# Differential attention with an expert layer on one core: keys fetched a head ahead in four pieces, and each tile's accumulating transfer cut in two

## The chip, the core and the metric

The kernel runs on one core of one Trainium2 chip. The metric is the device time of one launch in microseconds (us), lower is better. Three runs of the kernel before gave 5014.39, 5021.3 and 5032.56 us, so 5021.3 us is the median.

## What is computed

x is [2, 2048, 512]. It is layer-normed, and the output is x plus an attention and plus a mixture of experts, both of the normed x:

```
q1,k1,q2,k2,v = heads(xn @ w.T)                    # 16 heads of 32, f32
a = softmax(q1 k1 / sqrt(32)) - lam[h] * softmax(q2 k2 / sqrt(32))
attn = (a @ v) @ o_w.T
ffn  = shared(xn) * sigmoid(xn @ Wse) + sum over top 4 of 32 experts (cap 64)
out  = x + attn + ffn
```

There are 2 batches x 16 heads = 32 (batch, head) pairs, here called heads, and for each one two score matrices of 2048 x 2048. The difference of the two softmaxes is formed before it is multiplied by v.

## The kernel before

Five stages follow one another: `project` (normalise, route, q/k/v to DRAM), `attend`, `shared`, `experts`, `finish`. The change is in `attend` alone, which fills the span from about 530 to 3827 us.

**Tiles.** `attend` goes through 32 heads; a head has 4 blocks (`i`) of 4 tiles (`t`), a tile is 128 query rows, so there are 512 tiles. For a tile, `half` (L613) makes four pieces of scores in PSUM (matrix 1 and 2, 1024 keys each); VectorE's `lift` (L735) takes each of them to SBUF, negated, and finds the row extremum; ScalarE's `exp` (L704) makes the exponentials of 2048 keys in place, with their sum. So p[t][0] and p[t][1], [128, 2048] f32 each, hold the two numerators.

**Joining the two.** GpSimd's `scale` (L800) works out the coefficient -lam * sum1 / sum2 of each row (L805, L808), multiplies p[t][1] by it in two instructions (L811: columns 512 to 2047, L812: columns 0 to 511), and adds it to p[t][0] in two ways: columns 512 to 2047 by an accumulating DMA from SBUF to SBUF that it issues itself (L815, 768 KB, semaphore `summed[t]`), and columns 0 to 511 by an add of its own (L817, semaphore `joined`). GpSimd does this in order, tile after tile.

**The rest.** TensorE turns p[t][0] in four groups of 512 columns (`turn`, L628): group 0 waits for `joined`, group 1 for `summed[t]`; groups 2 and 3 have no wait of their own on the sum, as they come after group 1. ScalarE and VectorE copy each group from PSUM (L701, L754), and `meet` (L645) multiplies by v.

**Order.** Each engine runs a fixed order. TensorE's `step(i, t)` (L667) is half 0, turn 0, half 1, turn 1, half 2, part of a meet, turn 2, half 3, turn 3, where the halves are those of the tile of this step and the turns those of the tile three steps back (TURN = 3). A meet of a pair of tiles begins five steps after its first tile (MEET = 5). A wait in `turn` therefore holds up the next scores too, and with them VectorE. The score PSUM has two buffers, p has four tiles.

**Loads.** SyncE's queue (`loads`, L564) refills q[t] for the next block once the scores of tile t of the block before are made: four transfers of 32 KB per tile. In the iteration that loads the queries of a head's first block it issues, ahead of the queries of tile 0, the whole keys of that head, four transfers of 512 KB (L574; 32 partitions with one row of 16 KB each) into the other half of the double buffer `k`. The values of a head (256 KB, [128, 16, 32], L584) are issued with the last tile of its second block, once the meets of the head before are over (`av_done`). `results` (L590) stores 32 KB every second tile. All transfers, GpSimd's too, share the core's 16 DMA engines.

Of the kernel before, what the change touches and what calls it, by code (L numbers as in the profile page):

```python
# [5 lines left out]
ALU = mybir.AluOpType  # L6
ACT = mybir.ActivationFunctionType
F32 = mybir.dt.float32
# [59 lines left out]
def stand(eng, passed):  # L68


    eng.sem_inc(passed, 1)
# [433 lines left out]
def attend(nc, qd, kd, vd, lam, od):  # L505
# [4 lines left out]
    with ExitStack() as ctx:  # L510
# [26 lines left out]
        scores, lifted, expd, coefs, scaled, joined = map(sem, ("scores", "lifted", "expd", "coefs", "scaled", "joined"))  # L537
        recipd = sem("recipd")
        summed = [sem(f"summed{t}") for t in range(TPB)]
        turned, read_dve, read_act, av_done, o_read, folded, o_ready, kept = map(  # L540
            sem, ("turned", "read_dve", "read_act", "av_done", "o_read", "folded", "o_ready", "kept"))
        o_slot = [sem(f"o_slot{j}") for j in range(2)]
# [18 lines left out]

        @block.sync
        def _(sp):
            def loads(g, c, new_head=None, v_head=None):  # L564

                i = g * BPB + c
                for t in range(TPB):
                    if not isinstance(i, int) or i:
                        sp.wait_ge(scores, i * 16 - 16 + 4 * t + 4)
                    if t == 0 and new_head is not None:  # L570
                        for part in range(2):
                            for dup in range(2):
                                r = part * 64 + dup * DH
                                sp.dma_start(k[r:r + DH, bass.ds(new_head % 2, 1), :, :].bitcast(F32).rearrange("p o m t -> p (o m) t"),  # L574
                                             kd[part, bass.ds(new_head * DH, DH), :, :]).then_inc(k_in, 16)
                    for dup in range(2):
                        for part in range(2):
                            r = dup * 64 + part * DH
                            sp.dma_start(q[t][r:r + DH, :, :].bitcast(F32),
                                         qd[part, bass.ds(g * DH, DH), :, bass.ds(c * BLK + t * P, P)]).then_inc(q_in[t], 16)  # L580
                    if t == 3 and v_head is not None:
                        if not isinstance(v_head, int) or v_head:
                            sp.wait_ge(av_done, v_head * (S // P // 2))
                        sp.dma_start(v[:, :, :], vd[bass.ds(v_head, 1), :, :, :].rearrange("o p t d -> (o p) t d")).then_inc(v_in, 16)  # L584
                    if t % 2:
                        done = tile_of(i, t, TPB + LEAVE)
                        if done:
                            results(done[0], done[1] // 2)

            def results(i, j):  # L590
                sp.wait_ge(o_ready, i * 2 + j + 1)
                stand(sp, passed)
                dst = od[bass.ds(i // (H * BPB), 1), bass.ds(i % BPB, 1), 2 * j:2 * j + 2, :, bass.ds((i // BPB) % H, 1), :]
                sp.dma_start(dst.rearrange("b c t p h d -> (b c h p) t d"), o_out[j][:, :, :])\
                  .then_inc(o_slot[j], 16)

            sp.dma_start(lamb[:, :], lam.broadcast_to([P, H])).then_inc(lam_in, 16)
            loads(0, 0, new_head=0, v_head=0)
            for c in range(1, BPB):
                loads(0, c)  # L600
            with sp.Fori(1, HEADS) as g:
                loads(g, 0, new_head=g)
                loads(g, 1, v_head=g)
                with sp.Fori(2, BPB) as c:
                    loads(g, c)
            for n in range(PAIRS - 5, PAIRS):
                results(n // 2, n % 2)
            for j in range(2):
                sp.wait_ge(o_slot[j], ITERS * 16 + 16)

        @block.tensor
        def _(pe):
            def half(i, t, n):  # L613

                if n == 0:
                    pe.wait_ge(q_in[t], i * 64 + 64)
                    if t == 0:
                        pe.wait_ge(k_in, (i // BPB) * 64 + 64)
                if not isinstance(i, int) or i or t or n >= 2:
                    pe.wait_ge(lifted, i * 16 + 4 * t + n - 1)  # L620
                for c in range(2):
                    at = (n % 2) * HALF + c * 512
                    last = pe.matmul(p_s[n % 2][:, c * 512:(c + 1) * 512], q[t][:, n // 2, :],  # L623
                                     k[:, bass.ds((i // BPB) % 2, 1), n // 2, at:at + 512].rearrange("p o t -> p (o t)"),
                                     start=True, stop=True)
                last.then_inc(scores, 1)

            def turn(i, t, n):  # L628

                if n == 0:
                    pe.wait_ge(joined, i * 4 + t + 1)
                elif n == 1:
                    pe.wait_ge(summed[t], i * 16 + 16)
                if n >= 2:
                    pe.wait_ge(*reads(i, t, n - 2))
                elif not isinstance(i, int) or i or t:
                    pe.wait_ge(*reads(*((i, t - 1) if t else (i - 1, TPB - 1)), n + 2))
                for c in range(4):  # L640
                    at = (4 * n + c) * P
                    last = pe.transpose(p_t[n % 2][:, c, :], p[t][0][:, at:at + P], ident[:, :])  # L642
                last.then_inc(turned, 1)

            def meet(i, j, n):  # L645

                if n == 0:
                    pe.wait_ge(o_read, i * 2 + j + 1)
                    pe.wait_ge(v_in, (i // BPB) * 16 + 16)
                    pe.wait_ge(*reads(i, 2 * j + 1, 3))  # L650
                    pe.wait_ge(*reads(i, 2 * j, 0))
                for c in range(4):
                    last = pe.matmul(p_o[c * DH:(c + 1) * DH, :], v[:, 4 * n + c, :], aT[j][:, 4 * n + c, :],  # L653
                                     start=(n == 0), stop=(n == 3), tile_position=(0, c * DH))
                if n == 3:
                    last.then_inc(av_done, 1)

            def fold_o(i, j):

                pe.wait_ge(o_read, i * 2 + j + 2)  # L660
                if not isinstance(i, int) or i or j:
                    pe.wait_ge(o_ready, i * 2 + j)
                for c in range(2):
                    last = pe.matmul(p_f[:, c, :], o_sb[:, c * P:(c + 1) * P], fold[:, :], start=True, stop=True)
                last.then_inc(folded, 1)

            def step(i, t):  # L667
                here, old, meets, met, left = (tile_of(i, t, b) for b in (0, TURN, MEET, MET, LEAVE))
                if here:
                    half(i, t, 0)  # L670
                if old:
                    turn(*old, 0)
                if here:
                    half(i, t, 1)
                if old:
                    turn(*old, 1)
                if here:
                    half(i, t, 2)
                if t % 2 and meets:
                    meet(meets[0], meets[1] // 2, 0)  # L680
# [12 lines left out]

            pe.wait_ge(consts, 2)
            run(pe, step)
# [89 lines left out]
        def _(pool):  # L785
# [14 lines left out]
            def scale(i, h, t):  # L800
# [7 lines left out]
                pool.tensor_tensor(coef[:, t:t + 1], coef1[:, :], recip[:, t:t + 1], ALU.mult).then_inc(coefs, 1)  # L808
                pool.wait_ge(coefs, 2 * n + 2)
                stand(pool, passed)  # L810
                pool.tensor_scalar(p[t][1][:, SENT:S], p[t][1][:, SENT:S], coef[:, t:t + 1], 1.0, ALU.mult, ALU.mult).then_inc(scaled, 1)  # L811
                pool.tensor_scalar(p[t][1][:, 0:SENT], p[t][1][:, 0:SENT], coef[:, t:t + 1], 1.0, ALU.mult, ALU.mult).then_inc(scaled, 1)  # L812
                pool.wait_ge(scaled, 2 * n + 1)
                stand(pool, passed)
                pool.dma_start(p[t][0][:, SENT:S], p[t][1][:, SENT:S], accum_op=ALU.add).then_inc(summed[t], 16)  # L815
                pool.wait_ge(scaled, 2 * n + 2)
                pool.tensor_tensor(p[t][0][:, 0:SENT], p[t][0][:, 0:SENT], p[t][1][:, 0:SENT], ALU.add).then_inc(joined, 1)  # L817

            with pool.Fori(0, B) as b:
# [586 lines left out]
```

## Time and profile before

| | |
|---|---|
| median of 3 runs | 5021.3 us |
| the profiled execution: its time / its span | 5021.96 us / 5020.3 us |
| granted TensorE clock, mean | 0.957 |
| busy share of the span | PE 88%, PEld 66%, DVE 69%, ACT 66%, POOL 52% |
| DMA queue of GpSimd / of SyncE, share of 16 engines | 41.9% / 25.9% |
| packets | 492334; under 512 B 131315 |
| accumulating transfers (L815) | 512 of 768 KB, 6.0 us from issue to landing |

A busy share is taken over the whole span, in which stages with different limits follow one another, so it does not say what bounds the attention. For that the profile is read by stretches of the attention alone: how much each engine is busy in a tile, and which wait ends last where none of them is.

### The profile page before, as it was taken

What the parts mean: (1) busy time and instruction counts of PE and PEld (TensorE: products, weight loads), DVE (VectorE), ACT (ScalarE), POOL (GpSimd) and SP (SyncE); (2) the same over time, 40 slices, a digit from 0 to 9 for tenths busy, and PEclk for the clock granted to TensorE, in tenths of its full rate; (3) what the DMA queues carried; (4) which work ended last, traced back from release to release, by engine and by line L of the source; (5) the groups of instructions that cost most, each with busy time, mean ns of one, the idle gap of its engine ahead of it and who ended that gap; (6) DMA issues with size and microseconds to landing.
All of it is one profiled execution on the core that took longest, in us unless ns stands there. A gap on an engine that the chain in (4) does not pass through costs nothing. (4 is left out here: it accounts for less than half of the span.)

```text
span 5020.3 us, 109641 instructions
## 1 busy us (share of the span) xinstructions
PE 4440.9 (88%) x31568; PEld 3292.6 (66%) x31568; DVE 3460.5 (69%) x7046; ACT 3292.6 (66%) x4730; POOL 2618.2 (52%) x3291
## 2 busy tenths in 40 slices
PE   8999788888888888888888888888887999999998
PEld 6888555555555555555555555555556999998776
DVE  4443689998899989998999889998996222321115
ACT  3333688898888888898989888888985211211111
POOL 3222477777777767776777777776773000000110
PEclk9999899999999999999999999999999999998999
DMA  8665688888788888888888878888886010003977
GB/s 279 204 202 197 148 170 167 170 168 178 162 170 167 173 168 168 170 171 174 165 170 170 178 162 170 167 175 167 168 170 152 28 38 36 30 34 132 283 221 277
DMA packets 492334, 815.48 MB, mean 162 GB/s; under 512 B 131315, under 2 KB 339187, under 8 KB 486144
## 3 DMA queue, kind: packets, MB, share of 16 engines
q0 software_dynamic: 89984, 423.99, 41.9%
q1 hardware_dynamic: 381184, 365.72, 25.9%
q10 hardware_dynamic: 21120, 25.17, 1.5%
q8 instruction: 27, 0.44, 0.0%
q14 instruction: 19, 0.16, 0.0%
HBM read 281.50 MB, written 160.71 MB: 88 GB/s over the span
## 5 line engine op out<-in xcount | busy, mean ns | idle before, releaser
L710 ACT ACTIVATE attend_p<-attend_p,attend_nmax 128x2048 f32<-128x2048 f32 x1024 | 2064.5, 2016 | 114.9 <-DVE attend_p L744 114.0
L642 PE MATMUL attend_p_t<-attend_ident,attend_p 128*128 128x128 f32 x8192 | 1314.3, 284 | 476.2 <-ACT attend_aT L701 239.7
L642 PEld LDWEIGHTS attend_p_t<-attend_ident,attend_p 128*128 128x128 f32 x8192 | 960.3, 143 | 1059.6 <-issue 482.1
L623 PE MATMUL attend_p_s<-attend_k,attend_q 128*128 (+1 forms) x4096 | 1491.5, 446 | 25.2 <-DMA attend_q<-qd 21.7
L744 DVE TENSOR_SCALAR_CACHE_REDUCE attend_p<-attend_p_s 128x1024 f32<-128x1024 f32 x1024 | 1244.6, 1215 | 263.5 <-PE attend_p_s L623 263.4
L744 DVE TENSOR_SCALAR_CACHE_REDUCE attend_p<-attend_p_s,attend_low 128x1024 f32<-128x1024 f32 x1024 | 1310.4, 1280 | 106.0 <-PE attend_p_s L623 72.7
L701 ACT ACTIVATE attend_aT<-attend_p_t 128x512 f32<-128x512 f32 x1536 | 866.4, 599 | 288.5 <-PE attend_p_t L642 288.5
L811 POOL TENSOR_SCALAR attend_p<-attend_p,attend_coef 128x1536 f32<-128x1536 f32 x512 | 794.5, 1552 | 107.7 <-POOL attend_coef L808 107.7
L817 POOL TENSOR_TENSOR attend_p<-attend_p 128x512 f32<-128x512 f32 x512 | 807.5, 1577 | 0.0
L623 PEld LDWEIGHTS attend_p_s<-attend_k,attend_q 128*128 128x128 f32 x4096 | 635.8, 195 | 69.6 <-issue 27.4
L653 PE MATMUL attend_p_o<-attend_aT,attend_v 128*32 128x256 f32 x8192 | 574.9, 400 | 1.0 <-ACT attend_o_sb L728 1.0
L815 POOL DMA_DIRECT2D attend_p<-attend_p x512 | 441.7, 863 | 10.1 <-POOL attend_p L812 5.1
L653 PEld LDWEIGHTS attend_p_o<-attend_aT,attend_v 128*32 128x32 f32 x8192 | 219.4, 112 | 290.0 <-issue 163.8
L1073 POOL MEMSET experts_ident<- 128x128 f32 x1 | 0.2, 209 | 766.4 <-POOLq L830 766.4
L805 POOL TENSOR_TENSOR attend_coef<-attend_sums,attend_lamb 128x1 f32<-128x1 f32 x512 | 100.0, 195 | 560.0 <-ACT attend_p L710 559.7
L754 DVE COPY attend_aT<-attend_p_t 128x512 f32<-128x512 f32 x512 | 351.3, 686 | 2.6 <-PE attend_p_t L642 2.6
L812 POOL TENSOR_SCALAR attend_p<-attend_p,attend_coef 128x512 f32<-128x512 f32 x512 | 351.4, 686 | 0.0
L989 DVE SCALAR_TENSOR_TENSOR shared_gg<-shared_th,shared_p_g 128x256 f32<-128x256 f32 x176 | 74.1, 421 | 389.3 <-ACT shared_th L953 389.3
L953 ACT ACTIVATE shared_th<-shared_p_g 128x256 f32<-128x256 f32 x176 | 67.6, 384 | 335.1 <-PE shared_p_g L65 335.1
L214 POOL DMA_INDIRECT xe<-project_xn,project_idx x128 | 124.9, 975 | 310.3 <-DVE project_idx L441 273.7
L334 ACT ACTIVATE project_both<-project_p_proj 128x512 fp32r<-128x512 f32 x128 | 76.4, 598 | 276.7 <-PE project_p_proj L65 273.9
L63 PE MATMUL shared_p_g<-shared_sxT,shared_wg_hi 128*128 128x256 f32 x704 | 198.9, 283 | 18.7 <-DMA shared_sxT<-xnt_d 11.6
(167 smaller groups left out, 6335.6 us busy)
## 6 DMA issues: line engine op xcount, KB each, us to landing
attend_p<-attend_p POOLq DMA_DIRECT2D x512, 768.0 KB, 6.0
attend_k<-kd SPq DMA_DIRECT2D x128, 512.0 KB, 8.2
attend_q<-qd SPq DMA_DIRECT2D x2048, 32.0 KB, 2.5
qd<-project_both SPq DMA_DIRECT2D x64, 512.0 KB, 2.9
kd<-project_both SPq DMA_DIRECT2D x64, 512.0 KB, 2.8
experts_ewg<-in_wge SPq DMA_DIRECT2D x32, 704.0 KB, 6.0
experts_ewu<-in_wue SPq DMA_DIRECT2D x32, 704.0 KB, 7.6
shared_sxT<-xnt_d SPq DMA_DIRECT2D x16, 1024.0 KB, 4.8
```

The costliest lines, as they stand in the source:

```text
L63: pe.matmul(out, a[0], b[0], start=first, stop=False)
L623: last = pe.matmul(p_s[n % 2][:, c * 512:(c + 1) * 512], q[t][:, n // 2, :], k[:, bass.ds((i // BPB) % 2, 1), n // 2, at:at + 512].rearran ...
L642: last = pe.transpose(p_t[n % 2][:, c, :], p[t][0][:, at:at + P], ident[:, :])
L653: last = pe.matmul(p_o[c * DH:(c + 1) * DH, :], v[:, 4 * n + c, :], aT[j][:, 4 * n + c, :], start=(n == 0), stop=(n == 3), tile_position=( ...
L701: act.activation(aT[t // 2][:, 4 * n:4 * n + 4, (t % 2) * P:(t % 2 + 1) * P], p_t[n % 2][:, :, :], ACT.Copy)\
L710: act.activation(p[t][m][:, :], p[t][m][:, :], ACT.Exp, bias=nmax[:, t, m:m + 1], scale=-1.0, accum_out=sums[:, t, m:m + 1]).then_inc(expd, 1)
L744: dve.tensor_scalar(p[t][m][:, at:at + HALF], p_s[n % 2][:, :], -1.0, low[:, t, m:m + 1] if n % 2 else HUGE, ALU.mult, ALU.min, accum_out= ...
L754: dve.tensor_copy(aT[ot // 2][:, 0:4, (ot % 2) * P:(ot % 2 + 1) * P], p_t[0][:, :, :]).then_inc(read_dve, 1)
L811: pool.tensor_scalar(p[t][1][:, SENT:S], p[t][1][:, SENT:S], coef[:, t:t + 1], 1.0, ALU.mult, ALU.mult).then_inc(scaled, 1)
L812: pool.tensor_scalar(p[t][1][:, 0:SENT], p[t][1][:, 0:SENT], coef[:, t:t + 1], 1.0, ALU.mult, ALU.mult).then_inc(scaled, 1)
L815: pool.dma_start(p[t][0][:, SENT:S], p[t][1][:, SENT:S], accum_op=ALU.add).then_inc(summed[t], 16)
L817: pool.tensor_tensor(p[t][0][:, 0:SENT], p[t][0][:, 0:SENT], p[t][1][:, 0:SENT], ALU.add).then_inc(joined, 1)
```

## The change

The keys of head g + 1 are issued while the first block of head g is worked on (in the call that loads the queries of its second block), one quarter after the queries of each of the four tiles. The first head's keys are issued ahead of the loop, and the last head is taken out of the loop since nothing follows it. The values are loaded at the same place as before, with both sides of the transfer written as [128, 512], so that each partition is one run of 2 KB.

GpSimd scales p[t][1] in two equal halves. The accumulating transfer is cut: columns 512 to 1023 (256 KB, `summed[t]`) and columns 1024 to 2047 (512 KB, new semaphores `summed_far[t]`), both issued ahead of the add L817. The second waits for the second scale. On TensorE turn 1 waits for the first transfer, and turn 2 now waits for the second.

```diff
+            def load_k(head, part, dup):
+                r = part * 64 + dup * DH
+                sp.dma_start(k[r:r + DH, bass.ds(head % 2, 1), :, :]...,
+                             kd[part, bass.ds(head * DH, DH), :, :]).then_inc(k_in, 16)
...
-                    if t == 0 and new_head is not None:
-                        for part in range(2):
-                            for dup in range(2):
-                                ...
                     for dup in range(2):
                         for part in range(2):
                             ...   # the queries of the tile
+                    if next_head is not None:
+                        load_k(next_head, t // 2, t % 2)
                     if t == 3 and v_head is not None:
                         ...
-                        sp.dma_start(v[:, :, :], vd[...].rearrange("o p t d -> (o p) t d")).then_inc(v_in, 16)
+                        sp.dma_start(v[:, :, :].rearrange("p t d -> p (t d)"),
+                                     vd[...].rearrange("o p t d -> (o p) (t d)")).then_inc(v_in, 16)
...
-            with sp.Fori(1, HEADS) as g:
-                loads(g, 0, new_head=g)
-                loads(g, 1, v_head=g)
+            with sp.Fori(1, HEADS - 1) as g:
+                loads(g, 0)
+                loads(g, 1, next_head=g + 1, v_head=g)
...
                 elif n == 1:
                     pe.wait_ge(summed[t], i * 16 + 16)
+                elif n == 2:
+                    pe.wait_ge(summed_far[t], i * 16 + 16)
...
-                pool.tensor_scalar(p[t][1][:, SENT:S], ...).then_inc(scaled, 1)
-                pool.tensor_scalar(p[t][1][:, 0:SENT], ...).then_inc(scaled, 1)
+                pool.tensor_scalar(p[t][1][:, 0:HALF], ...).then_inc(scaled, 1)
+                pool.tensor_scalar(p[t][1][:, HALF:S], ...).then_inc(scaled, 1)
                 pool.wait_ge(scaled, 2 * n + 1)
                 stand(pool, passed)
-                pool.dma_start(p[t][0][:, SENT:S], p[t][1][:, SENT:S], accum_op=ALU.add).then_inc(summed[t], 16)
+                pool.dma_start(p[t][0][:, SENT:HALF], p[t][1][:, SENT:HALF], accum_op=ALU.add).then_inc(summed[t], 16)
                 pool.wait_ge(scaled, 2 * n + 2)
+                stand(pool, passed)
+                pool.dma_start(p[t][0][:, HALF:S], p[t][1][:, HALF:S], accum_op=ALU.add).then_inc(summed_far[t], 16)
                 pool.tensor_tensor(p[t][0][:, 0:SENT], ...).then_inc(joined, 1)
```

SENT is 512, HALF 1024, S 2048.

## Rows read from the trace of the kernel before

**Rows 1.** Windows: length, busy us and instructions per engine, granted clock, DMA share, GB/s
```profile
519.00:3830.00 3311.00, 2803.04 (x21534) 1884.05 (x21532) 2906.20 (x5632) 2893.41 (x3843) 2426.97 (x3081) 0.95 0.81 168
1951.40:2053.70 102.30, 87.52 (x674) 58.65 (x673) 90.80 (x177) 90.31 (x121) 75.81 (x97) 0.95 0.82 169
1985.40:2053.70 68.30, 62.88 (x503) 42.54 (x504) 66.84 (x131) 66.36 (x89) 55.77 (x72) 1.00 0.80 165
```

**Rows 2.** Waits, 570 to 3800 us: who for whom, total us, times, longest
```profile
POOL attend_coef L805 <- ACT attend_p L710: 538.5, 493, 10.5
...
PE attend_p_t L642 <- DMA attend_p<-attend_p: 234.6, 36, 8.6
```

**Rows 3.** Timeline at two head changes: start, length, engine, instruction, idle before
```profile
1951.37 2.02 SPq L574 DMA_DIRECT2D attend_k<-kd  x4
...
1952.65 0.85 POOL L815 DMA_DIRECT2D attend_p<-attend_p  x1
...
1966.85 1.11 PE L642 MATMUL attend_p_t<-attend_ident,attend_p 128*128 128x128 f32 x4 [7.26 <-DMA attend_p<-attend_p]
...
2053.67 2.01 SPq L574 DMA_DIRECT2D attend_k<-kd  x4
```

**Rows 4.** Windows around the first of them, columns as in rows 1
```profile
1951.37:1959.59 8.22, 7.12 (x53) 4.59 (x52) 8.11 (x15) 8.22 (x13) 6.96 (x10) 1.00 1.05 228
1959.59:1966.85 7.26, 0.01 (x1) 0.01 (x1) 2.06 (x6) 1.29 (x2) 5.91 (x7) 0.72 0.99 207
1966.85:1972.60 5.75, 5.75 (x30) 3.53 (x31) 1.23 (x2) 3.18 (x4) 0.00 (x0) 0.50 1.05 214
```

**Rows 5.** Timeline of POOL, two starts of L805 eight tiles apart
```profile
1999.95 0.19 POOL L805 TENSOR_TENSOR attend_coef<-attend_sums,attend_lamb 128x1 f32<-128x1 f32 x1 [0.64 <-ACT attend_p L710]
...
2046.29 0.19 POOL L805 TENSOR_TENSOR attend_coef<-attend_sums,attend_lamb 128x1 f32<-128x1 f32 x1 [0.64 <-ACT attend_p L710]
```

**Rows 6.** Timeline of one tile's sum on POOL and its turns 0, 1, 2
```profile
2002.91 0.87 POOL L815 DMA_DIRECT2D attend_p<-attend_p  x1
...
2003.53 1.59 POOL L817 TENSOR_TENSOR attend_p<-attend_p 128x512 f32<-128x512 f32 x1
...
2008.83 0.66 PE L642 MATMUL attend_p_t<-attend_ident,attend_p 128*128 128x128 f32 x4 [0.83 <-ACT attend_aT L701]
...
2009.79 0.60 PE L642 MATMUL attend_p_t<-attend_ident,attend_p 128*128 128x128 f32 x4
...
2011.79 0.66 PE L642 MATMUL attend_p_t<-attend_ident,attend_p 128*128 128x128 f32 x4
```

**Rows 7.** DMA issues: xcount, KB each, median us from issue to landing
```profile
attend_p<-attend_p POOLq DMA_DIRECT2D x512, 768.0 KB, 6.0
...
attend_q<-qd SPq DMA_DIRECT2D x2048, 32.0 KB, 2.5
...
attend_v<-vd SPq DMA_DIRECT2D x32, 256.0 KB, 3.8
```

**Rows 8.** Costliest groups: line, engine, shapes, count, busy us, mean ns, idle before
```profile
L811 POOL TENSOR_SCALAR attend_p<-attend_p,attend_coef 128x1536 f32<-128x1536 f32 x512 | 794.5, 1552 | 107.7 <-POOL attend_coef L808 107.7
...
L815 POOL DMA_DIRECT2D attend_p<-attend_p x512 | 441.7, 863 | 10.1 <-POOL attend_p L812 5.1
...
L812 POOL TENSOR_SCALAR attend_p<-attend_p,attend_coef 128x512 f32<-128x512 f32 x512 | 351.4, 686 | 0.0
```

**Rows 9.** Timeline of POOL, two tiles in a row without a wait for ACT
```profile
1283.55 0.49 POOL L805 TENSOR_TENSOR attend_coef<-attend_sums,attend_lamb 128x1 f32<-128x1 f32 x1
...
1288.65 0.46 POOL L805 TENSOR_TENSOR attend_coef<-attend_sums,attend_lamb 128x1 f32<-128x1 f32 x1
```

**Rows 10.** Line L1087 (expert stage), accumulating indirect DMAs of POOL: ns min, median, max
```profile
L1087 POOL DMA_INDIRECT acc<-experts_ye,experts_tok x32: 1410/1417/1526, 4630.8 to 4893.2; - x32
```

**Rows 11.** Timeline: values issued on SP's queue, first meet that reads them
```profile
2006.25 0.37 SPq L584 DMA_DIRECT2D attend_v<-vd  x1
...
2010.79 1.07 PE L653 MATMUL attend_p_o<-attend_aT,attend_v 128*32 128x256 f32 x16
```

More of the change, by code:

```diff
@@ L539, in attend @@
         summed = [sem(f"summed{t}") for t in range(TPB)]
+        summed_far = [sem(f"summed_far{t}") for t in range(TPB)]
         turned, read_dve, read_act, av_done, o_read, folded, o_ready, kept = map(
@@ L563, in _, with loads @@
         def _(sp):
-            def loads(g, c, new_head=None, v_head=None):
+            def load_k(head, part, dup):
+                r = part * 64 + dup * DH
+                sp.dma_start(k[r:r + DH, bass.ds(head % 2, 1), :, :].bitcast(F32).rearrange("p o m t -> p (o m) t"),
+                             kd[part, bass.ds(head * DH, DH), :, :]).then_inc(k_in, 16)
+            def loads(g, c, next_head=None, v_head=None):
                 i = g * BPB + c
@@ L569, in loads @@
                         sp.wait_ge(scores, i * 16 - 16 + 4 * t + 4)
-                    if t == 0 and new_head is not None:
-                        for part in range(2):
-                            for dup in range(2):
-                                r = part * 64 + dup * DH
-                                sp.dma_start(k[r:r + DH, bass.ds(new_head % 2, 1), :, :].bitcast(F32).rearrange("p o m t -> p (o m) t"),
-                                             kd[part, bass.ds(new_head * DH, DH), :, :]).then_inc(k_in, 16)
                     for dup in range(2):
@@ L583, in loads @@
                             sp.wait_ge(av_done, v_head * (S // P // 2))
-                        sp.dma_start(v[:, :, :], vd[bass.ds(v_head, 1), :, :, :].rearrange("o p t d -> (o p) t d")).then_inc(v_in, 16)
+                        sp.dma_start(v[:, :, :].rearrange("p t d -> p (t d)"),
+                                     vd[bass.ds(v_head, 1), :, :, :].rearrange("o p t d -> (o p) (t d)")).then_inc(v_in, 16)
                     if t % 2:
@@ L597, in _ @@
             sp.dma_start(lamb[:, :], lam.broadcast_to([P, H])).then_inc(lam_in, 16)
-            loads(0, 0, new_head=0, v_head=0)
-            for c in range(1, BPB):
+            for n in range(4):
+                load_k(0, n // 2, n % 2)
+            loads(0, 0, v_head=0)
+            loads(0, 1, next_head=1)
+            for c in range(2, BPB):
                 loads(0, c)
-            with sp.Fori(1, HEADS) as g:
-                loads(g, 0, new_head=g)
-                loads(g, 1, v_head=g)
+            with sp.Fori(1, HEADS - 1) as g:
+                loads(g, 0)
+                loads(g, 1, next_head=g + 1, v_head=g)
                 with sp.Fori(2, BPB) as c:
                     loads(g, c)
+            loads(HEADS - 1, 0)
+            loads(HEADS - 1, 1, v_head=HEADS - 1)
+            for c in range(2, BPB):
+                loads(HEADS - 1, c)
             for n in range(PAIRS - 5, PAIRS):
@@ L810, in scale @@
                 stand(pool, passed)
-                pool.tensor_scalar(p[t][1][:, SENT:S], p[t][1][:, SENT:S], coef[:, t:t + 1], 1.0, ALU.mult, ALU.mult).then_inc(scaled, 1)
-                pool.tensor_scalar(p[t][1][:, 0:SENT], p[t][1][:, 0:SENT], coef[:, t:t + 1], 1.0, ALU.mult, ALU.mult).then_inc(scaled, 1)
+                pool.tensor_scalar(p[t][1][:, 0:HALF], p[t][1][:, 0:HALF], coef[:, t:t + 1], 1.0, ALU.mult, ALU.mult).then_inc(scaled, 1)
+                pool.tensor_scalar(p[t][1][:, HALF:S], p[t][1][:, HALF:S], coef[:, t:t + 1], 1.0, ALU.mult, ALU.mult).then_inc(scaled, 1)
                 pool.wait_ge(scaled, 2 * n + 1)
                 stand(pool, passed)
-                pool.dma_start(p[t][0][:, SENT:S], p[t][1][:, SENT:S], accum_op=ALU.add).then_inc(summed[t], 16)
+                pool.dma_start(p[t][0][:, SENT:HALF], p[t][1][:, SENT:HALF], accum_op=ALU.add).then_inc(summed[t], 16)
                 pool.wait_ge(scaled, 2 * n + 2)
+                stand(pool, passed)
+                pool.dma_start(p[t][0][:, HALF:S], p[t][1][:, HALF:S], accum_op=ALU.add).then_inc(summed_far[t], 16)
                 pool.tensor_tensor(p[t][0][:, 0:SENT], p[t][0][:, 0:SENT], p[t][1][:, 0:SENT], ALU.add).then_inc(joined, 1)
```

## The prediction

> **What bounds the kernel now.** I read the windows first, then the waits, then the timeline where the longest wait stands. Over the attention VectorE is busy 2906 of 3311 us, 88% [rows 1], which is no bound yet. But between two head changes, in a stretch of 68.3 us, VectorE is busy 66.8 and ScalarE 66.4 us, 98 and 97% [rows 1]: there a tile costs what these two need. Eight tiles take 2046.29 - 1999.95 = 46.3 us [rows 5], so 5.79 us each, or 92.6 us for a head's 16. A head really takes 2053.67 - 1951.37 = 102.3 us [rows 3]. So 9.7 us per head are lost at one place, and there are 31 such places: 300 us.
>
> The waits name it: TensorE waited 36 times, 234.6 us in all, for the accumulating transfer [rows 2]. The timeline shows why. At 1951.37 the queue of SyncE issues four key transfers, 2 MB. At 1952.65 GpSimd issues a tile's accumulating transfer, and the turn that needs it starts at 1966.85, after 7.26 us of idle TensorE [rows 3]. That is 14.2 us after the issue, where the median landing is 6.0 [rows 7]. The 16 DMA engines are full in all three windows, share 0.99 to 1.05 [rows 4]. The other 2.4 of the 9.7 us come behind the stall: the granted clock is 1.00 ahead of it, 0.72 while TensorE idles and 0.50 (1.2 of 2.4 GHz) in the 5.75 us after [rows 4].
>
> How much DMA work is the keys? A stretch without them has a share of 0.80 over 68.3 us or 11.8 tiles, 4.6 us of all 16 engines per tile; a whole head has 0.82 x 102.3 = 83.9 us, 16 x 4.6 = 73.9 of it for tiles [rows 1]. The keys are the other 10 us, 2.5 us per piece.
>
> **The change part by part.**
>
> Keys moved. The old place loses its burst: minus 9.7 us at 31 heads, 300 us, and the slow clock goes with the stall. At the new place, four tiles in a row carry 2.5 us more each. Their DMA work is 4.6 + 2.5 = 7.1 us per tile against a tile's 5.8 to 6.0, so a backlog of 1.1 to 1.3 us per tile builds up, 4.4 to 5.2 in four; I take 4.6. The pieces have almost three blocks of time before their head begins, so the keys themselves are never late. SyncE's queue issues one more transfer of some 0.5 us, as four take 2.02 [rows 3], in four tiles of 16, beside slack: nothing.
>
> The accumulating transfer in two. Now one landing serves turn 1. In a plain tile it is issued at 2002.91, lands 6.0 later, and turn 1 starts at 2009.79, 6.9 after the issue: 0.9 us of slack, and that is why the keys hurt so much [rows 6, 7]. Afterwards turn 1 needs 256 KB only, and turn 2, at 2011.79 or 8.9 after the first issue, needs the other 512 KB. The work is the same, the second issue is up to 0.9 later, so the far part lands 6.0 to 6.9 after the first issue, with 2.0 to 2.9 us of slack. Of the 4.6 us backlog some 2.2 remain as a stall per head, in the order half 3, turn 3, next half 0 behind turn 2, so VectorE sees it. The wait instruction itself is free on TensorE.
>
> GpSimd's work. The two scales cost 1552 + 686 = 2238 ns; two of 1024 columns, on the line through these two points, cost the same [rows 8]. New is a second issue. What it costs decides the case, since it comes 512 times. From below: the add starts 2003.53 - 2002.91 = 0.62 us after the issue [rows 6], so at least 0.62. Its own duration is 0.863 [rows 8]. From above: an accumulating issue of the indirect kind takes 1.417 [rows 10]. I take 0.86, the row of the same operation: the add seems to start earlier because its record begins while the issue is still being worked on.
>
> The Trainium skill, GPSIMD Engine Reference, section 3 (Performance versus the Vector engine), gives 4497 ns for a tensor_tensor add of 2048 f32 elements. As an estimate, a quarter of that is 1.1 us plus dispatch, where this trace records 1.59 for the 512-element add [rows 6]: the missing part would be the wait behind the issue, and so speaks for 0.86 and against 0.62. No run here shows the add alone.
>
> GpSimd's loop without any wait for others is seen once: L805 at 1283.55 and again at 1288.65, 5.10 us [rows 9]. So far it hid in the 5.79: GpSimd waited for ScalarE 493 times [rows 2]. With 0.86 more it needs 5.96 us per tile and becomes the bound of the plain tile, 0.17 more than the 5.79 of now. `joined` comes 0.86 later; it was there at 2005.12 for a turn 0 at 2008.83, 3.7 us of slack [rows 6], so latency costs nothing, only the rate does.
>
> Do the two losses add? No: while TensorE stalls for 2.2 us, GpSimd, which can be behind by up to some 2.6 us (8.9 less a landing of 6.3) before turn 2 is late, catches up, and in a head it falls behind by 16 x 0.17 = 2.7. The larger of the two counts, and I add 0.6 us per head for what doesn't overlap, between 0 and the whole 2.2.
>
> Values. A partition's 2 KB are one run where there were 16 of 128 B. They are issued at 2006.25, land 3.8 later [rows 7], and are first read at 2010.79 [rows 11]: 0.7 us of slack. A piece of keys now stands ahead of them on the same queue, up to 2.5 us of work. Fewer packets give back some of it. Between 0 and 1.8 us per head, inside the 0.6 above, as GpSimd catches up in that stall too.
>
> **The sum.** Before: 511 x 5.79 + 31 x 9.7 = 2959 + 301 = 3260. After: 511 x 5.96 + 31 x 0.6 = 3046 + 19 = 3065, that is 195 us less. The profiled execution took 5022.0 us with a span of 5020.3, and stood 0.7 us above the median of the runs, which moves nothing: 5022 - 195 = 4827 us.
>
> **The rivals.**
>
> Second issue nearly free (0.62): 5.10 + 0.62 = 5.72 stays under 5.79, VectorE remains the bound, and the 2.2 us stall counts in full: 31 x (9.7 - 2.2) = 232 less, 4790. The start of the add speaks for it, the durations against. If the keys hide wholly too, all 301 go: 4721.
>
> The pieces hurt as the burst did: each piece is served ahead of the sums, as the burst was (nothing landed for 14.2 us), and the far part, a transfer of its own, brings its own latency of some 2 us; a 32 KB transfer takes 2.5 us to land [rows 7], so most of that doesn't depend on size. Then the slack of turn 2 is used up and 4.6 + 2 = 6.6 us per head are stalled: 99.2 us per head instead of 102.3, 96 less in 31 heads, 4926. The Trainium skill, DMA: Bandwidth & Descriptors, section on the anatomy of a DMA, has a fixed 2.0 us and bytes at 436 GB/s per transfer; by it, as an estimate, the two parts cost 2.6 and 3.2 us and one of 768 KB 3.8. This trace has 6.0 for the latter, with no sign of how two would overlap.
>
> Slower: GpSimd's issue has a fixed part that is paid again and waits for the first one's rings. From 0.62 to 1.42 it is bounded by rows only; at 3260 / 511 = 6.38 us per tile, so from 1.28 per issue on, the gain is gone. At 1.42 a tile costs 6.52: 511 x 6.52 = 3332, 72 more, 5094. For it: no row shows two accumulating issues back to back. Against it: 512 issues took 0.863 with little scatter.
>
> **How the numbers follow.** Forecast (GpSimd the bound at about 5.96) 0.55, by itself 4790 to 4880; cheap issue 0.15; all hidden 0.04; pieces hurt 0.15; slower by the issue 0.09; no net change 0.02. The range 4765 to 4925 holds the first two and most of the fourth. About 0.3% (15 us) is what a measurement of this kernel can tell from none. Faster 0.88, same 0.03, slower 0.09.
>
> **What would show it.** At a head change no idle of TensorE before turn 1 and a clock of 1.00; a head near 96 us. L815 and the new issue back to back, starts 0.86 apart (0.62: first rival). L805 almost without a wait for ScalarE and starts 5.96 apart; VectorE at 95% in plain tiles. Waits for the transfer at turn 2, in the tiles that carry key pieces, a few us per head; 6 or more: second rival. Waits for the values at L653 would show the values late. I am wrong if GpSimd still idles between tiles, or if its period is over 6.2.

## The result, and the profile after

The changed kernel takes 4973.3 us (median of 4 runs, 4969.7 to 4984.6) against 5018.8 us (the median of 4 runs of the kernel before): ratio 0.9909, 95% interval 0.9883 to 0.9934. It is 45 us faster, 0.9%, which is small but clear of the interval; 195 us were forecast, and the time lies above the range. Its profiled execution took 4969.7 us.

The rate was met. The timeline of GpSimd in plain tiles of the kernel after (start, length, engine, line, operation; starts in us):

```profile
2039.03 0.85 POOL L827 DMA_DIRECT2D attend_p<-attend_p  x1
2039.66 1.09 POOL L830 DMA_DIRECT2D attend_p<-attend_p  x1
2040.22 1.84 POOL L831 TENSOR_TENSOR attend_p<-attend_p 128x512 f32<-128x512 f32 x1
2041.47 0.73 POOL L817 TENSOR_TENSOR attend_coef<-attend_sums,attend_lamb 128x1 f32<-128x1 f32 x1
...
2044.94 0.86 POOL L827 DMA_DIRECT2D attend_p<-attend_p  x1
```

The issue L827 comes every 2044.94 - 2039.03 = 5.91 us, and the tile's first instruction L817 starts without any idle time ahead of it, where it waited 0.64 us for ScalarE before [rows 5]. Each record begins while the one ahead is still at work: the second issue starts 0.63 after the first and is recorded with 1.09 us, the add after it with 1.84 where it had 1.59 [rows 6]. The loop went from 5.10 [rows 9], which was seen once, to 5.92 us (the median over 511 tiles), so the second issue costs 0.82 us.

The waits of the kernel after, 570 to 3800 us (who for whom, total us, times, longest):

```profile
POOL attend_coef L817 <- ACT attend_p L722: 121.1, 44, 5.4
...
PE attend_p_t L654 <- DMA attend_p<-attend_p: 113.2, 122, 3.5
...
PE attend_p_o L665 <- DMA attend_v<-vd: 89.8, 30, 3.8
```

GpSimd waited for ScalarE 493 times before and now 44 times. TensorE's wait for the sums fell from 234.6 [rows 2] to 113.2 us. The third row is new: in 30 heads TensorE waits 3.0 us for the values. The timeline of that place in one head:

```profile
2082.39 0.76 SPq L567 DMA_DIRECT2D attend_k<-kd  x1
2083.94 0.36 SPq L586 DMA_DIRECT2D attend_v<-vd  x1
...
2088.42 0.73 PE L633 MATMUL attend_p_s<-attend_k,attend_q 128*128 x2
2091.58 1.93 PE L665 MATMUL attend_p_o<-attend_aT,attend_v 128*32 128x256 f32 x16 [2.43 <-DMA attend_v<-vd]
```

The fourth key piece is issued at 2082.39, the values 1.55 us behind it on the same queue. They are needed at about 2089 and there at 2091.6, 7.6 us after their issue, where 3.8 was usual [rows 7]. The trace also has the start of every DMA packet (a packet is one contiguous run that a DMA engine moves). In this head the first packet of the fourth piece starts at 2085.3, 2.9 us after the issue, and the last at 2088.0; the packets of the values start only behind it, at 2088.2, and the last ends at 2091.1. The windows (busy us and instructions of PE, PEld, DVE, ACT, POOL; clock; DMA share; GB/s) show what follows, and the last row is a stretch of plain tiles:

```profile
2085.70:2089.10 3.40, 3.36 (x19) 2.21 (x17) 3.17 (x6) 3.38 (x6) 3.40 (x4) 1.00 1.01 218
2089.10:2091.60 2.50, 0.07 (x4) 0.03 (x4) 2.27 (x5) 2.13 (x4) 1.76 (x4) 0.92 1.08 242
2091.60:2094.80 3.20, 3.20 (x24) 1.93 (x24) 0.00 (x0) 0.90 (x3) 3.20 (x5) 0.53 1.12 218
...
2010.00:2060.00 50.00, 45.89 (x371) 31.12 (x370) 49.04 (x97) 48.28 (x64) 47.01 (x60) 1.00 0.84 158
```

The DMA engines are full through the first three, and the granted clock falls to 0.53 after the idle time, as it fell to 0.50 behind the burst [rows 4]: in these 3.2 us VectorE doesn't run at all. In plain tiles GpSimd is busy 94% of the time; it was 82% [rows 1]. VectorE is busy 98% as before, so its share doesn't show that it has stopped being the bound.

The DMA issues after (count, KB, median us to landing) have both halves, which land 3.5 and 5.7 us after their own issues; the second issue comes 0.63 us behind the first, so the far half lands 6.3 us after the first:

```profile
attend_p<-attend_p POOLq DMA_DIRECT2D x512, 512.0 KB, 5.7
attend_p<-attend_p POOLq DMA_DIRECT2D x512, 256.0 KB, 3.5
attend_k<-kd SPq DMA_DIRECT2D x128, 512.0 KB, 7.0
```

### The profile page after: what moved, and what is told of

The parts are those of the page before. It is cut to its first block and busy times, and to the rows that moved or that the text cites. A ratio compares the mean times of both kernels' runs of the same rounds, so it can differ in the third digit from the quotient of the medians.

```text
span 4968.1 us, 111081 instructions
## 1 busy us (share of the span) xinstructions
PE 4447.3 (90%) x31568; PEld 3299.5 (66%) x31568; DVE 3458.8 (70%) x7046; ACT 3311.5 (67%) x4730; POOL 3036.0 (61%) x3803
## 3 DMA queue, kind: packets, MB, share of 16 engines
q1 hardware_dynamic: 381184, 365.72, 26.0%
## 5 line engine op out<-in xcount | busy, mean ns | idle before, releaser
L654 PE MATMUL attend_p_t<-attend_ident,attend_p 128*128 128x128 f32 x8192 | 1300.8, 282 | 318.6 <-ACT attend_aT L713 194.7
L831 POOL TENSOR_TENSOR attend_p<-attend_p 128x512 f32<-128x512 f32 x512 | 944.5, 1845 | 0.0
L665 PE MATMUL attend_p_o<-attend_aT,attend_v 128*32 128x256 f32 x8192 | 567.8, 396 | 90.8 <-DMA attend_v<-vd 89.8
L823 POOL TENSOR_SCALAR attend_p<-attend_p,attend_coef 128x1024 f32<-128x1024 f32 x512 | 572.6, 1118 | 107.7 <-POOL attend_coef L820 107.7
L830 POOL DMA_DIRECT2D attend_p<-attend_p x512 | 565.4, 1104 | 15.6 <-issue 15.6
L824 POOL TENSOR_SCALAR attend_p<-attend_p,attend_coef 128x1024 f32<-128x1024 f32 x512 | 570.6, 1114 | 0.0
L1087 POOL MEMSET experts_ident<- 128x128 f32 x1 | 0.2, 209 | 764.9 <-POOLq L844 764.9
L827 POOL DMA_DIRECT2D attend_p<-attend_p x512 | 438.7, 857 | 1.6 <-POOL attend_p L824 1.0
L817 POOL TENSOR_TENSOR attend_coef<-attend_sums,attend_lamb 128x1 f32<-128x1 f32 x512 | 321.9, 629 | 141.9 <-ACT attend_p L722 141.3
```

Source lines behind the costliest of these rows:

```text
L823: pool.tensor_scalar(p[t][1][:, 0:HALF], p[t][1][:, 0:HALF], coef[:, t:t + 1], 1.0, ALU.mult, ALU.mult).then_inc(scaled, 1)
L824: pool.tensor_scalar(p[t][1][:, HALF:S], p[t][1][:, HALF:S], coef[:, t:t + 1], 1.0, ALU.mult, ALU.mult).then_inc(scaled, 1)
L827: pool.dma_start(p[t][0][:, SENT:HALF], p[t][1][:, SENT:HALF], accum_op=ALU.add).then_inc(summed[t], 16)
L830: pool.dma_start(p[t][0][:, HALF:S], p[t][1][:, HALF:S], accum_op=ALU.add).then_inc(summed_far[t], 16)
```

## The experiments

"A head" below is the distance of GpSimd's add L817 (its line moves with the edits) from the one 16 tiles on, the mean over the trace's heads without the first; "plain" is the median from one tile to the next. Every fourth tile takes longer (5.98 us), so 16 tiles of a stretch without key transfers take 92.5 us where VectorE and ScalarE are the bound, and not 16 x 5.75 = 92.0; where GpSimd is the bound they take 16 x 5.92 = 94.7. Times are medians, the ratio is to the kernel before in the same rounds.

| run | us | ratio, 95% interval | a head | plain |
|---|---|---|---|---|
| before | 5018 to 5025 | | 102.1 | 5.75 |
| the change | 4973.3 | 0.9909, 0.9883 to 0.9934 | 100.3 | 5.92 |
| k_block3 | 4870.5 | 0.9716, 0.9678 to 0.9755 | 97.0 | 5.92 |
| k_only | 4960.3 | 0.9868, 0.9838 to 0.9898 | 100.1 | 5.75 |
| split_only | 5018.0 | 0.9995, 0.9982 to 1.0008 | 101.9 | 5.92 |
| no_keys | 4819.0 | 0.9603, 0.9574 to 0.9633 | 95.3 | 5.92 |
| k_only_block3 | 4820.2 | 0.9599, 0.9577 to 0.9622 | 95.6 | 5.76 |
| early_block3 | 4868.8 | 0.9693, 0.9669 to 0.9716 | 97.3 | 5.85 |
| sent384 | 4854.5 | 0.9665, 0.9641 to 0.9689 | 96.6 | 5.76 |
| k128_block3 | 4760.1 | 0.9488, 0.9461 to 0.9515 | 93.6 | 5.75 |
| stride4_block3 | 4741.7 | 0.9431, 0.9416 to 0.9447 | 93.1 | 5.75 |
| halves8 | 4742.0 | 0.9446, 0.9422 to 0.9470 | 93.0 | 5.75 |
| stride4_halves8 | 4729.2 | 0.9410, 0.9395 to 0.9426 | 92.8 | 5.75 |
| burst_stride4 | 4926.1 | 0.9796, 0.9779 to 0.9814 | 99.0 | 5.74 |

**Where the pieces stand (k_block3).**

```diff
-                loads(g, 1, next_head=g + 1, v_head=g)
-                with sp.Fori(2, BPB) as c:
-                    loads(g, c)
+                loads(g, 1, v_head=g)
+                loads(g, 2, next_head=g + 1)
+                loads(g, 3)
```

> The changed kernel with one difference: the four key pieces of the next head are issued with the queries of the third block's load instead of the second's, so they no longer stand ahead of the values on SyncE's queue. Theory 1 (of the 4.6 us per head that GpSimd still idles, the values' wait of 3.0 us behind the fourth piece is the larger part; GpSimd's 5.92 us per tile is the rest): the values' wait of 90 us in total goes, a head falls from 100.3 to about 97 us, the kernel to 4870 to 4895 us. Theory 2 (the pieces delay the accumulating transfers wherever they stand, and the values' wait only fills the same idle time): the wait moves to turn 2, the time stays at 4955 to 4975 us.

4870.5 us, theory 1. The waits of this kernel:

```profile
POOL attend_coef L817 <- ACT attend_p L722: 25.5, 41, 2.8
PE attend_p_o L665 <- DMA attend_v<-vd: 22.0, 23, 1.3
```

The wait for the values fell from 89.8 to 22.0 us and GpSimd's idle time from 121.1 to 25.5. The same four pieces one block later are worth 103 us, more than twice what the change gained.

**Each half of the change alone (k_only, split_only).** k_only is the change with

```diff
-                pool.dma_start(p[t][0][:, SENT:HALF], ...).then_inc(summed[t], 16)
-                ...
-                pool.dma_start(p[t][0][:, HALF:S], ...).then_inc(summed_far[t], 16)
+                pool.dma_start(p[t][0][:, SENT:S], ...).then_inc(summed[t], 16)
```

and the scales and waits of before; split_only is the kernel before with the opposite.

> The changed kernel with the accumulating transfer whole again: GpSimd scales 1536 and 512 columns, issues one transfer of 768 KB, turn 1 waits for it, nothing waits at turn 2. Keys in four pieces as changed. Theory 1: GpSimd needs 5.10 us per tile again and no longer bounds; plain tiles go at 5.79 us. But turn 1 has 0.9 us of slack only, so each of four pieces of 2.5 us stalls TensorE some 1.6 us and the values still wait: 99 to 102 us per head, 4920 to 5010 us, with the waits at turn 1. Theory 2 (the second transfer only costs and protects from nothing): pieces stall no more than they do now, a head takes 92.6 + 4.5 = 97 us, 4850 to 4880 us.

> The kernel before with only the two halves: two scales of 1024 columns, transfers of 256 and 512 KB, turn 2 waits for the second. Keys in one burst of 2 MB at the head change and values as before. Theory 1: GpSimd bounds the plain tile at 5.92 us, 94.7 us per head; during the burst's stall GpSimd catches up some 2.6 us, and turn 2 has 2 us more slack than turn 1 had: 100 to 102 us per head, 4960 to 5020 us, so little or no gain over before. Theory 2 (bound and stall add in full): 94.7 + 9.7 = 104.4 us per head, 5085 us, slower than before.

k_only takes 4960.3 us and a head 100.1: theory 1. Its keys alone bring all of the gain. split_only takes 5018.0, no change at all, at the upper edge of its theory 1. Its plain tiles cost more, 94.7 against 92.5 us in 16, and what a head takes above that falls from 9.6 (102.1 less 92.5) to 7.2 us (101.9 less 94.7). Its waits:

```profile
PE attend_p_t L645 <- DMA attend_p<-attend_p: 224.3, 48, 9.0
POOL attend_coef L808 <- ACT attend_p L713: 188.0, 31, 7.1
```

TensorE's wait is hardly shorter, 224.3 against 234.6 us [rows 2]. So it is not the stall that shrank by 2.4 us: GpSimd makes up its lag during the stall, and the two losses overlap by that much. It waits 31 times, once per burst, 6.1 us each: it catches up and still idles.

**What the keys cost in all (no_keys).**

```diff
-            loads(0, 1, next_head=1)
+            loads(0, 1)
...
-                        pe.wait_ge(k_in, (i // BPB) * 64 + 64)
+                        pe.wait_ge(k_in, 64)
```

> The changed kernel without any key load after the first head's: every head reads the first head's keys, the part that is left out is the loading of 31 heads' keys. All else as changed. It shows what the keys cost in all. Theory 1: the attention is then bound by GpSimd alone, 5.92 us per tile, L817 never waits for ScalarE, the values' wait is gone: 94.7 us per head, 31 x 5.6 us less than the changed kernel, about 4800 us. Theory 2 (the idle time of GpSimd comes with the values or with its own late starts, not with the keys): waits for the values stay, above 97 us per head, 4870 us or more.

4819.0 us, 95.3 us per head: theory 1. With the keys gone GpSimd's rate is nearly the whole: 16 x 5.92 = 94.7. So of the changed kernel's 100.3 us per head 5.0 belong to the keys, 0.6 are there without them, and by k_block3 3.3 of the 5.0 go when the keys no longer stand ahead of the values.

**Is the split worth anything once the pieces stand right (k_only_block3)?** The edits of k_only and k_block3 together.

> The accumulating transfer whole again (one issue of 768 KB, turn 1 waits for it), key pieces in the third block's load. GpSimd needs 5.10 us per tile and bounds nothing, plain tiles go at 5.78 us. Theory 1 (a key piece costs what the 0.9 us of slack at turn 1 doesn't cover, and no GpSimd bound hides it): the values' wait of 2.5 us per head of the run with whole transfer and pieces beside the values goes, 97 to 98 us per head, 4870 to 4900 us, the same as the split one with pieces in the third block: what the split saves in stalls it pays in issues. Theory 2 (the stall was mostly the values'): 94 to 95 us per head, 4790 to 4820 us.

4820.2 us, the upper edge of theory 2, though not because no stall is left. Its waits:

```profile
POOL attend_coef L815 <- ACT attend_p L720: 326.2, 493, 5.8
PE attend_p_t L652 <- DMA attend_p<-attend_p: 118.8, 129, 3.1
```

TensorE still waits 118.8 us for the sums, 3.8 per head, against 123.5 in k_block3. So the split saves nothing of that wait and costs rate in each of 512 tiles: without it the kernel is 50 us faster. (The rate alone would cost 94.7 - 92.5 = 2.2 us per head; a head differs by 97.0 - 95.6 = 1.4, so some of it is hidden in the stalls.)

**Two ways to keep the slack and relieve GpSimd (early_block3, sent384).** early_block3 issues the whole transfer between the two scales:

```diff
                 pool.tensor_scalar(p[t][1][:, SENT:S], ...).then_inc(scaled, 1)
-                pool.tensor_scalar(p[t][1][:, 0:SENT], ...).then_inc(scaled, 1)
                 pool.wait_ge(scaled, 2 * n + 1)
                 stand(pool, passed)
                 pool.dma_start(p[t][0][:, SENT:S], ...).then_inc(summed[t], 16)
+                pool.tensor_scalar(p[t][1][:, 0:SENT], ...).then_inc(scaled, 1)
```

> As the one with the whole transfer and the pieces in the third block, but GpSimd issues the transfer right after the scale of its 1536 columns, ahead of the scale of the first 512, 0.69 us earlier less a wait of some 0.2 for that scale's end. Theory 1 (slack at turn 1 is what the pieces eat): 0.5 us more slack takes 0.5 us off the first piece's stall and little off the later ones, as they queue up: 0.5 to 1.5 us per head, 4830 to 4870 us. Theory 2 (the pieces fill the engines, and only the amount of DMA work counts): no change against the one that issues later, within 10 us.

4868.8 us lies inside the range of theory 1, but only because k_only_block3, from which both theories count, came out at 4820 and not at the 4870 to 4900 expected. Against that kernel it is 49 us slower, where theory 1 had a gain and theory 2 no change: both missed. TensorE's wait for the sums rose from 118.8 to 159.0 us. The timeline of its GpSimd shows the reason:

```profile
2000.79 1.55 POOL L821 TENSOR_SCALAR attend_p<-attend_p,attend_coef 128x1536 f32<-128x1536 f32 x1 [0.20 <-POOL attend_coef L818]
2002.92 0.88 POOL L824 DMA_DIRECT2D attend_p<-attend_p  x1 [0.59 <-POOL attend_p L821]
2003.55 1.01 POOL L825 TENSOR_SCALAR attend_p<-attend_p,attend_coef 128x512 f32<-128x512 f32 x1
2004.64 1.29 POOL L827 TENSOR_TENSOR attend_p<-attend_p 128x512 f32<-128x512 f32 x1
```

The issue waits 0.59 us behind the scale it depends on, not the 0.2 that I took, since nothing stands between them any more. From the start of that scale to the issue it is 2.14 us (median), where k_only_block3 has 2.17: the transfer is 0.03 us earlier and not 0.5. And GpSimd's loop grows to 5.85 us, which makes it the bound (it waits for ScalarE 63 times, 493 times in k_only_block3). The same rows settle the question of the prediction what the add costs alone: it takes 1.29 us when a scale is ahead of it and 1.59 behind an issue [rows 6], and the scale of 512 columns takes 1.01 behind an issue and 0.69 otherwise [rows 8].

sent384 keeps the split and shortens the add:

```diff
-SENT = S // 4
+SENT = 384
...
                 if n == 0:
                     pe.wait_ge(joined, i * 4 + t + 1)
-                elif n == 1:
                     pe.wait_ge(summed[t], i * 16 + 16)
```

> The split kernel with pieces in the third block, with the border SENT between GpSimd's own add and the first transfer moved from column 512 to 384; turn 0 waits for both. GpSimd's add shrinks by a quarter, by some 0.28 us of its 5.92 per tile, to 5.64, under the 5.78 of VectorE; the transfers carry 64 KB more per tile. Theory 1 (GpSimd's rate is what the split costs): plain tiles fall to 5.78 us, a head from 97.0 to 94.5 to 96 us as stalls of the pieces, so far hidden, show; 4790 to 4840 us. Theory 2 (the transfers bound as much as GpSimd): plain tiles stay above 5.85 us, 4860 us or more.

Plain tiles fell to 5.76 us as theory 1 has it, so GpSimd's rate was the bound, but the time, 4854.5, is above its range: the stall at the pieces rose to 4.1 us per head (96.6 less 92.5), with 137.5 us of TensorE waits. Relieving GpSimd gives back 16 of the 50 us that the split costs. The rest may be the added 64 KB per tile or the stall that GpSimd's lag no longer covers; which of the two wasn't tried. TensorE has one wait more per tile here than before, and plain tiles take 5.76 against 5.75 us: that the wait instruction itself costs nothing, as the prediction has it, this run bears out.

**What a piece costs, and why (k128_block3, stride4_block3, halves8).** All three start from k_only_block3. k128_block3 and stride4_block3 change only where a piece lands:

```diff
-                r = part * 64 + dup * DH
-                sp.dma_start(k[r:r + DH, bass.ds(head % 2, 1), :, :]..., kd[part, bass.ds(head * DH, DH), :, :])
+                sp.dma_start(k[:, bass.ds(head % 2, 1), part, at:at + HALF]..., kd[0, 0:P, part, at:at + HALF])   # k128
+                r = part * 2 + dup
+                sp.dma_start(k[r:P:4, bass.ds(head % 2, 1), :, :]..., kd[part, bass.ds(head * DH, DH), :, :])     # stride4, the queries alike
```

> As the one with the whole transfer and the pieces in the third block, but each piece of 512 KB writes all 128 partitions with 4 KB each, where it wrote 32 partitions with 16 KB each. It reads the same fixed rows of the keys in DRAM for every head, so the scores are not those of the reference; amount of bytes, place and count of transfers are kept. Theory 1 (a piece occupies the engines for 2.5 us because its rows of 16 KB go to 32 partitions only): the work per piece falls towards that of values or weights per byte, some 1.2 us, the waits at turn 1 fall to a third or less, 93 to 95 us per head, 4770 to 4810 us. Theory 2 (512 KB from DRAM cost 2.5 us in whatever shape): no change, 4870 to 4900 us.

> Whole transfer, key pieces in the third block, and the partition order of keys and queries changed: where a transfer wrote 32 neighbouring partitions it writes every fourth one, with the same 16 KB per partition. The sum over partitions, so the scores, stay the same. Theory 1 (which 32 partitions a piece writes decides its 2.5 us: neighbours can be written at half the rate of the whole): as the pieces over 128 partitions, 93.6 us per head, 4755 to 4780 us. Theory 2 (the length of a row, 16 KB against 4 KB, is what made the difference there): no change, 4815 to 4825 us.

4760.1 and 4741.7 us: theory 1 in both, each some 10 us below its range, and stride4 excludes the row length, since its rows still have 16 KB. TensorE's waits for the sums in stride4_block3:

```profile
PE attend_p_t L652 <- DMA attend_p<-attend_p: 21.5, 45, 1.8
```

118.8 us became 21.5. The share of SyncE's queue, in k_only_block3 and then in stride4_block3 (queue: packets, MB, share of 16 engines over the span), tells how much work went:

```profile
q1 hardware_dynamic: 381184, 365.72, 26.7%
```

```profile
q1 hardware_dynamic: 381184, 365.72, 24.2%
```

The same packets and bytes take 0.267 x 4818 - 0.242 x 4759 = 135 us less, 4.3 us per head. Not all of it is the keys', as the queries, as many bytes in packets of 512 B, land elsewhere too. The packet records tell them apart: a packet of 16 KB took 1.21 us in the median (mean 1.07) and now 0.61 (mean 0.64), so a piece of 32 packets went from 2.1 to 1.3 us of all 16 engines, 3.5 us per head. The other 0.8 lie with small packets, of the queries and stores above all. k128_block3, where the queries stayed as they were, has 24.6%, 117 us less.

halves8 leaves the partitions, halves the pieces and spreads them over the third and the fourth block:

```diff
-                loads(g, 3)
+                loads(g, 3, next_head=g + 1)
...
-                             kd[part, bass.ds(head * DH, DH), :, :]).then_inc(k_in, 16)
+                             kd[part, bass.ds(head * DH, DH), m, :]).then_inc(k_in, 16)   # m = c - 2
```

> Whole transfer, the keys of the next head in eight pieces of 256 KB (32 neighbouring partitions, 8 KB each), one per tile of the third and the fourth block, instead of four of 512 KB in the third. Theory 1 (a stall is what a piece's work exceeds the slack and the engines' idle share of a tile by: 2.5 us did, 1.25 us hardly does): the 3.2 us per head above 92.3 shrink to under 1, 4735 to 4760 us. Theory 2 (each piece brings its own delay, whatever its size): the same or more, 4815 to 4850 us.

4742.0 us, theory 1: with eight pieces of half the size TensorE waits 12.1 us for the sums, though each piece still lands on neighbouring partitions. The DMA work didn't shrink with it: the queues of GpSimd and SyncE took 44.0 + 26.7% of 4818 us, 3406 us, in k_only_block3 and 47.0 + 25.7% of 4739 us, 3445 us, here. (Size and spread over eight tiles changed together; neither was tried alone.)

**The best version, and the old place with cheap keys (stride4_halves8, burst_stride4).** The first takes both edits, the second is the kernel before with every fourth partition.

> Both at once: every fourth partition, and eight pieces of 256 KB over two blocks. Theory 1: nothing of the keys' cost is left, 92.3 us per head, 4720 to 4740 us. Theory 2 (the remaining 1.2 us per head of the cheap pieces come from the queries' and stores' transfers): no better than the better of the two alone.

> The kernel before with one difference: keys and queries write every fourth partition instead of 32 neighbouring ones. The burst of 2 MB stands where it stood. Theory 1 (10 us of work in the burst become 5): the stall shrinks from 9.7 us per head to 3.5 to 4.5, 4840 to 4860 us, so the place of the keys was half of the matter only. Theory 2: no change, 5018 us.

stride4_halves8 takes 4729.2 us, 0.9410 of before: theory 1, and 244 us faster than the change. The step from either edit alone is small, 13 us, but its slowest run (4731.7) is below the fastest of both (4738.5). A window of 16 tiles:

```profile
2000.00:2092.30 92.30, 84.34 (x672) 57.03 (x672) 90.40 (x177) 89.49 (x121) 75.45 (x97) 1.00 0.90 186
```

VectorE is busy 90.4 of 92.3 us with the clock at 1.00: what is left is VectorE's and ScalarE's own work. burst_stride4 goes the way of theory 1 but to 4926.1 us only, not 4840 to 4860. A head still loses 6.5 us (99.0 less 92.5) where it lost 9.7. The turn behind the burst:

```profile
1939.75 1.11 PE L642 MATMUL attend_p_t<-attend_ident,attend_p 128*128 128x128 f32 x4 [4.97 <-DMA attend_p<-attend_p]
```

The idle time went from 7.26 [rows 3] to 4.97 us, and matmuls still start slow behind it: 1.11 us for four, as there, where plain tiles have 0.60 to 0.66 [rows 6]. What theory 1 had wrong is the work saved. SyncE's queue in this run (its share before was 25.9%):

```profile
q1 hardware_dynamic: 381184, 365.72, 24.1%
```

That is 0.259 x 5020 - 0.241 x 4944 = 109 us less, 3.4 us per burst and not 5, and a head is 3.1 us shorter: the stall shrank by about what the burst's work did. A 16 KB packet takes 0.82 us in the mean inside this burst and 0.64 in stride4_block3; why it costs more in a burst stays open.

## Why the prediction was wrong, step by step

**The bound before, the loss per head change, and its cause: right.** 9.7 us per head at the accumulating transfer behind the burst (9.6 as the mean over the trace). Of the runs with the keys in pieces away from the values, those with the whole transfer take 92.8 to 95.6 us per head (early_block3, bound by GpSimd, 97.3), where 16 plain tiles are 92.5; and the burst left in place keeps its stall with the split (split_only) and with cheaper keys (burst_stride4).

**The second issue, 0.86 us: right** (0.82 measured, loop 5.92 against 5.96). That GpSimd becomes the bound: right. In k_block3 against k_only_block3 it is worth 50 us. The reason given, that the add's record begins while the issue is still at work, is shown by the add of 1.29 us behind a scale. The estimate of 1.1 us plus dispatch for the add, a quarter of the 4497 ns that the Trainium skill has for 2048 elements (GPSIMD Engine Reference, section 3), agrees with the 1.29 us.

**The piece of keys, 2.5 us of all engines: right.** SyncE's queue took 26.0% of 4968 us in the changed kernel and 20.7% of 4815 in no_keys, 295 us less for the 124 pieces of 31 heads, 2.4 us each. It is not a fixed price of 512 KB, though: on every fourth partition it is about 0.9 us less.

**The step that failed: "I add 0.6 us per head for what doesn't overlap", and the values "inside the 0.6 above".** Measured are 100.3 - 94.7 = 5.6 us per head, 5.0 more than I had: 31 x 5.0 = 155 us. The loop of 5.92 gives 511 x 0.04 = 20 us back, so my own sum would have come to 4962, where the profiled execution took 4970. (The remaining 8 us are open.) Two terms were in it.

First the values. I had them 0 to 1.8 us late and called that covered. They were waited for 3.0 us, because they needed not only the fourth piece's 2.5 us but also the backlog of sums and pieces ahead of it, which I had worked out (4.6 us) and charged to the sums alone: all queues share 16 engines that were full for 9 us (share 1.01 to 1.12 in the windows). In the head shown, the fourth piece got its first packet 2.9 us after its issue, and the values theirs 2.9 us after the piece's. Moving the pieces one block away took 3.3 us per head off (k_block3). The clock's fall to 0.53 belongs to it.

Second the netting. GpSimd can be some 2.6 us behind and make up that much; but the stalls for sums (113.2 / 31 = 3.7 us) and values (2.9) came within five tiles and add up to 6.6 per head. Once GpSimd has caught up it idles: 121 us of waits, 3.9 per head. "The larger of the two counts" holds only as long as the stall is shorter than the lag; split_only shows the same overlap, 2.4 us per head of a stall three times as long.

**The slack that the split was to give: sized wrongly in its worth.** The median landing came out as forecast (6.3 us after the first issue, where 6.0 to 6.9 were forecast and 8.9 allowed), but it is the median of mostly plain tiles, and the wait for the sums is 123.5 us with the split and 118.8 without in the third block. The instruction ahead of each wait in the timeline tells the turn. In the changed kernel 90 of the 122 waits, 75 of 113.2 us or 2.4 per head, stand at turn 2, where 2.2 were forecast. The other 32 waits, 38 us or 1.2 per head, stand at turn 1: the near half of 256 KB was late too, which the prediction had put at nothing. That a backlog over several tiles delays whichever half is next, and so uses up the slack once and not per tile, fits this and is argued, not shown by a run of its own.

**The values written as one run: no effect.** I had "fewer packets". SyncE's queue has 381184 packets in both kernels, so the values went in runs of 2 KB before too: 32 x 2048 packets of 128 B would otherwise have become 32 x 128.

**The rivals.** Cheap issue: refuted by the loop of 5.92. Slower by the issue: refuted. "The pieces hurt as the burst did" came nearest (99.2 us per head, 4926 us), but through another place, the values, which its mechanism didn't name; that put the time outside the range.

## What to carry to other kernels

When a transfer is moved, list what comes next on its queue at the new place and when that is needed, as well as what it delays on the shared engines; here the new neighbour of the keys cost more than twice what the change gained. Work that is issued in each of 512 tiles to protect against a stall in 4 of 16 must be priced against the stall it removes: cutting the key pieces again and spreading them (a few issues per head) did what cutting the sums (every tile) did not. And two losses net out only up to the lag that the slower engine has when the stall comes.

## What the runs showed of the hardware

**Which partitions a transfer writes.** 32 neighbouring partitions of 16 KB cost almost twice what every fourth partition costs (2.1 and 1.3 us of all engines per piece; 1.21 and 0.61 us for the median packet of 16 KB). With the queries placed likewise it is 4.3 us of all engines per head, and 79 us of the kernel (4820.2 to 4741.7), with the same packets and bytes. Behind this, the Trainium skill, SBUF — State Buffer, section on the DMA port swizzle, has a rule by which partitions 0 to 31 reach 8 of 16 ports; worked out by the same rule, every fourth partition reaches all 16. The runs agree with it: half the time for the median packet.

**Records of GpSimd overlap an issue.** The instruction behind a DMA issue is recorded some 0.3 us too long (1.59 against 1.29, 1.01 against 0.69), as it begins 0.6 us into an issue of 0.86. Distances between starts over a whole loop are safe, single durations are not.

**The clock behind a shorter stall.** At the values' wait TensorE was idle for 2.5 us, and the granted clock was 0.53 in the 3.2 us that followed, so at its lower level (1.2 of 2.4 GHz) for nearly all of them, and 1.00 in the 5.2 us after them. I had charged the clock's fall to the burst alone.
